# Expert rows by transposing loads, their ids by a second queue, and a rearranged last stage

## What was changed

- The rows of a tile are loaded by a transposing DMA into an eight-slot buffer, already turned; TensorE's transposes and ScalarE's copy are gone. A slot is loaded again when the up matmuls of its old tile are done.
- Ids and weights go into a small buffer of their own, loaded from ScalarE's queue four tiles ahead.
- SyncE loads the middle x of one batch after every eighth tile, into 16 buffers in place of four.
- In the last stage GpSimd adds two of the four outputs (three batches ahead), so that TensorE has three identity matmuls a batch, four in the last; ScalarE normalizes in place of VectorE, with a shift that GpSimd makes. Each partition reads and stores four consecutive tokens in place of four 128 tokens apart.
- The number of tiles is 143 in place of 144, and in the Mamba stage one small GpSimd step is issued a slot later.

```diff
-NT = TOKENS * TOPK // TILE + NE
+NT = (TOKENS * TOPK + NE * (TILE - 1)) // TILE
...
-                    if n == 8 and not early(b, 1):
+                    if n == 9 and not early(b, 1):
                         post_shift(b - 1)
...
                 if not early(t, RING):
-                    sp.wait_ge(y_out[u % 4], scattered(t - RING, u))
-                sp.dma_start(xr[:].bitcast(U32)[:, u], rows_d[bass.ds(row, TILE), :].rearrange(
-                    "(p s) c -> p s c", s=2)).then_inc(rows_in[u], 16)
+                    sp.wait_ge(u_ps, t - RING + 1)
+                sp.dma_start_transpose(
+                    xT[:, u], rows_d.bitcast(BF16)[bass.ds(row, TILE), 0:3 * DM]
+                    ).then_inc(rows_in[u], 16)
...
+            for t in range(NT):
+                tile(t, t % RING)
+                if t % RING == RING - 1 and t // RING < NB:
+                    combine.load_xm(sp, t // RING)
...
             def tile(t, u):
-                ids = xr[:].bitcast(U32)
+                pool.wait_ge(meta_in[u], 16 * (t // RING + 1))
+                pool.sem_inc(e_passed, 1)
                 for sx, y_ready in ((0, y0_ready), (1, y1_ready)):
...
-                        yk_d, bass.IndirectOffsetOnAxis(ap=ids[:, u, sx, ID:ID + 1],
+                        yk_d, bass.IndirectOffsetOnAxis(ap=meta[:, u, sx, 0:1],
...
-            def evac_x(t, u):
...
-                nc.scalar.activation(xT[:, u % 4], pX[u % 2][:, 0:3 * TILE], ACT.Copy
-                                     ).then_inc(xT_ready, 1)
+            def load_meta(t, u):
+                row = act.value_load(tab_r[0:1, bass.ds(t, 1)], min_val=0, max_val=NE * REGION)
+                if not early(t, RING):
+                    act.wait_ge(y_out[u % 4], scattered(t - RING, u))
+                act.dma_start(meta[:, u], rows_d[bass.ds(row, TILE), ID:WEIGHT + 1].rearrange(
+                    "(s p) c -> p s c", s=2)).then_inc(meta_in[u], 16)
...
-                if not late(t, LEAD):
-                    turn(t + LEAD, (u + LEAD) % RING)
...
+    def load_xm(self, sp, c):
+        sp.dma_start(self.xm[:, c], self.x1_d[c].rearrange("(p j) c -> p j c", p=P)
+                     ).then_inc(self.xm_in, 16)
...
+            sp.dma_start(self.yk[:, u].rearrange("p j k c -> p (j k c)"),
+                         self.yk_d[c * L * TOPK:(c + 1) * L * TOPK, :].rearrange(
+                             "(p r) c -> p (r c)", p=P)).then_inc(self.yk_in[u], 16)
+
+    def gpsimd(self, pool):
+        nc = self.nc
+
+        def pair(c):
+            u = c % self.SETS
+            pool.wait_ge(self.yk_in[u], 16 * (c // self.SETS + 1))
+            nc.gpsimd.tensor_tensor(self.yk[:, u, :, 0], self.yk[:, u, :, 0], self.yk[:, u, :, 1],
+                                    ALU.add).then_inc(self.pair_ready, 1)
+
+        def shift(c):
+            q = c % 2
+            pool.wait_ge(self.r_ready, c + 1)
...
+            nc.gpsimd.tensor_tensor(self.mr[:, q], self.mv[:, q, :, 0], self.rr[:, q], ALU.mult
+                                    ).then_inc(self.mr_made, 1)
+            pool.wait_ge(self.mr_made, c + 1)
+            nc.gpsimd.tensor_scalar(self.mr[:, q], self.mr[:, q], -1.0, None, ALU.mult
+                                    ).then_inc(self.mr_ready, 1)
+
+        for c in range(3):
+            pair(c)
+        for c in range(NB):
+            shift(c)
+            if c + 3 < NB - 1:
+                pair(c + 3)
...
             for k in range(TOPK):
...
+                if k != 1 or alone:
...
+        def normal(c):
+            u, q = c % self.SETS, c % 2
+            act.wait_ge(self.mr_ready, c + 1)
...
+                last = nc.scalar.activation(
+                    self.nrm[:, q, j], self.sums[u][:, j * DM:(j + 1) * DM], ACT.Identity,
+                    scale=self.rr[:, q, j:j + 1], bias=self.mr[:, q, j:j + 1])
```

More of the change, by code:

```diff
@@ L1410, in expert_phase @@
     RING = 8
-    LEAD, LAG = 2, 2
+    LAG, AHEAD = 2, 4
     with ExitStack() as ctx:
@@ L1421, in sem @@
             return ctx.enter_context(nc.semaphore(name))
-        xr = sb("xr", [P, RING, 2, ROW], BF16)
-        xT = sb("xT", [P, 4, 3 * TILE], BF16)
+        meta = sb("meta", [P, RING, 2, 2], U32)
+        xT = sb("xT", [P, RING, 3, TILE], BF16)
         sg = sb("sg", [P, 2, FH * TILE])
@@ L1433, in expert_phase @@
         pO = [bank(f"pO{i}") for i in range(2)]
-        pick_made, xT_ps, xT_ready, g_ps, u_ps = (
-            sem(n) for n in ("pick_made", "xT_ps", "xT_ready", "g_ps", "u_ps"))
+        pick_made, g_ps, u_ps = (sem(n) for n in ("pick_made", "g_ps", "u_ps"))
         u_ready, sg_ready, glu_ready, it_ready, o_ps, y0_ready, y1_ready, e_passed = (
@@ L1439, in expert_phase @@
         rows_in = [sem(f"rows_in{r}") for r in range(RING)]
+        meta_in = [sem(f"meta_in{r}") for r in range(RING)]
         y_out = [sem(f"y_out{q}") for q in range(4)]
@@ L1442, in expert_phase @@
                           [t[:].bitcast(F32) for t in pX] + [t[:] for t in pG], y_out,
-                          ((xT_ready, NT), (sg_ready, NT)))
+                          ((sg_ready, NT),))
         block = ctx.enter_context(nc.Block())
@@ L1468, in tile @@
                 if not early(t, RING):
-                    sp.wait_ge(y_out[u % 4], scattered(t - RING, u))
-                sp.dma_start(xr[:].bitcast(U32)[:, u], rows_d[bass.ds(row, TILE), :].rearrange(
-                    "(p s) c -> p s c", s=2)).then_inc(rows_in[u], 16)
-            schedule(sp, tile)
+                    sp.wait_ge(u_ps, t - RING + 1)
[6 more added lines that the diff above has]
+                    combine.load_xm(sp, t // RING)
             combine.sync(sp)
@@ L1497, in _ @@
             schedule(pool, tile)
+            combine.gpsimd(pool)
         @block.scalar
         def _(act):
-            def evac_x(t, u):
-                act.wait_ge(xT_ps, t + 1)
-                if not early(t, 4):
-                    act.wait_ge(u_ps, t - 3)
-                nc.scalar.activation(xT[:, u % 4], pX[u % 2][:, 0:3 * TILE], ACT.Copy
-                                     ).then_inc(xT_ready, 1)
+            def load_meta(t, u):
[4 more added lines that the diff above has]
+                    "(s p) c -> p s c", s=2)).then_inc(meta_in[u], 16)
             def evac_y(t, u):
                 act.wait_ge(o_ps, t + 1)
+                act.wait_ge(meta_in[u], 16 * (t // RING + 1))
                 if not early(t, 4):
                     act.wait_ge(y_out[u % 4], scattered(t - 4, (u - 4) % RING))
-                weight = xr[:].bitcast(F32)[:, u, :, WEIGHT]
+                weight = meta[:].bitcast(F32)[:, u, :, 1]
                 nc.scalar.activation(yo[:, u % 4, 0], pO[u % 2][:, 0:DM], ACT.Copy,
@@ L1530, in tile @@
                     evac_y(t - LAG, (u - LAG) % RING)
-                if not late(t, LEAD):
-                    evac_x(t + LEAD, (u + LEAD) % RING)
-            for t in range(LEAD):
-                evac_x(t, t)
+                if not late(t, AHEAD):
+                    load_meta(t + AHEAD, (u + AHEAD) % RING)
+            for t in range(AHEAD):
+                load_meta(t, t)
             schedule(act, tile)
@@ L1569, in evac_y @@
                 dve.wait_ge(y0_ready, t + 1)
+                dve.wait_ge(meta_in[u], 16 * (t // RING + 1))
                 if not early(t, 4):
@@ L1590, in _ @@
             mm = nc.tensor.matmul
[L1592 to L1604, removed]
             def expert_of(t):
@@ L1612, in gate_up @@
                 q = u % 2
-                pe.wait_ge(xT_ready, t + 1)
+                pe.wait_ge(rows_in[u], 16 * (t // RING + 1))
                 for m, (ps, done, left) in enumerate(((pG, g_ps, sg_ready), (pU, u_ps, u_ready))):
@@ L1621, in gate_up @@
                                       w_all[:, bass.ds(m * 4 * CW + (e * FH + h) * P, P)],
-                                      xT[:, u % 4, part * TILE:(part + 1) * TILE],
+                                      xT[:, u, part],
                                       start=(part == 0), stop=(part == 2))
@@ L1647, in tile @@
                     down(t - LAG, u % 2, held[u - LAG])
-                if not late(t, LEAD):
-                    turn(t + LEAD, (u + LEAD) % RING)
-            for t in range(LEAD):
-                turn(t, t)
             pe.wait_ge(pick_made, 4)
@@ L1676, in __init__ @@
         self.yk = sb("yk", [P, SETS, JT, TOPK, DM])
-        self.xm = sb("xm", [P, SETS, JT, DM])
+        self.xm = sb("xm", [P, NB, JT, DM])
         self.nrm = sb("nrm", [P, 2, JT, DM])
@@ L1681, in __init__ @@
         self.lnv, self.rr = sb("lnvc", [P, 2, JT]), sb("rrc", [P, 2, JT])
+        self.mr = sb("mrc", [P, 2, JT])
         self.yk_in = [sem(f"yk_in{q}") for q in range(SETS)]
-        self.xm_in = [sem(f"xm_in{q}") for q in range(SETS)]
+        self.xm_in = sem("xm_in")
         self.stored = [sem(f"cstored{q}") for q in range(2)]
[L1685 to L1704, removed]
-    def sync(self, sp):
[L1707 to L1727, removed]
```

(101 more changed lines are left out.)

## What the kernel has to compute

```python
x = x + _layernorm(attn(_layernorm(x)))               # the "middle x"
h = _layernorm(x).reshape(8192, 128)
top_v, top_i = top_k(h @ router_weight.T + router_bias, 4)   # 16 experts
probs = softmax(top_v)
gate = einsum('th,eih->eti', h, wg) + gate_bias       # 128 -> 256
up   = einsum('th,eih->eti', h, wu) + up_bias
glu  = minimum(gate, 7) * sigmoid(1.702 * minimum(gate, 7))
out_e = einsum('eti,ehi->eth', (clip(up, -7, 7) + 1) * glu, wd) + down_bias
x = x + _layernorm(sum over the 4 chosen e of probs * out_e)
```

## Where the time went without the edit

| what | value |
|---|---|
| time, median of 3 runs | 1741.92 us (1737.24 to 1745.84) |
| profiled execution, own time / span | 1744.99 us / 1742.9 us |
| busy: TensorE, VectorE, GpSimd, ScalarE | 83%, 84%, 70%, 61% of the span |
| expert rows' loads (144), KB each | 194.0 |
| expert outputs' loads (16), KB each | 1024.0 |
| middle x loads (16), KB each | 256.0 |

### One profiled run, no edit

How to read it: one execution, slowest core, us unless ns; L and a number is a source line. 1 busy time by engine, 2 the same in 40 slices (tenths; PEclk the granted TensorE clock), 3 DMA queues, 4 the chain that set the end, 5 groups by cost and what they waited for, 6 DMA issues and landing times. The chain is left out here.

```text
span 1742.9 us, 27420 instructions
## 1 busy us (share of the span) xinstructions
PE 1442.0 (83%) x7081; PEld 833.8 (48%) x7081; DVE 1466.3 (84%) x2122; ACT 1063.4 (61%) x2135; POOL 1222.2 (70%) x1044
## 2 busy tenths in 40 slices
PE   3688889888888898898888878772499999999966
PEld 1333334333333343343333333331399989999822
DVE  3799999999998999999999999895377777777747
ACT  2765765765766657668667576454366666766601
POOL 3165588888887888788888877887476767677700
PEclk9699999999998999999999999996699999999989
DMA  6122222232332222322322223124244444434387
GB/s 73 56 74 72 74 87 104 90 109 78 106 110 80 87 104 90 109 100 88 112 81 102 84 82 108 69 80 130 84 118 119 115 114 119 122 112 119 98 289 265
DMA packets 139304, 183.52 MB, mean 105 GB/s; under 512 B 47683, under 2 KB 113999, under 8 KB 130966
## 3 DMA queue, kind: packets, MB, share of 16 engines
q1 hardware_dynamic: 108054, 133.75, 24.7%
q0 software_dynamic: 21504, 42.26, 7.1%
q10 hardware_dynamic: 9600, 5.79, 1.1%
HBM read 127.21 MB, written 56.60 MB: 105 GB/s over the span
## 5 line engine op out<-in xcount | busy, mean ns | idle before, releaser
L759 POOL TENSOR_TENSOR hc<-hs_wd,cs_bd 128x1024 f32<-128x1024 f32 x256 | 604.7, 2364 | 92.6 <-DVE hs_wd L930 75.5
L930 DVE TENSOR_TENSOR_SCAN hs_wd<-dA,pD 128x1024 f32<-128x1024 f32 x256 | 585.0, 2285 | 7.8
L1247 PE MATMUL pY<-hc,ident 128*128 128x512 f32 x1024 | 505.3, 612 | 3.9 <-POOL hc L759 3.1
L1491 POOL DMA_INDIRECT expert_out<-yo,xr x288 | 288.2, 1001 | 128.1 <-issue 97.7
L919 DVE TENSOR_TENSOR pD<-du,pB 128x1024 f32<-128x1024 f32 x256 | 313.8, 1226 | 31.8 <-PE pB L1238 10.7
L809 POOL DMA_INDIRECT expert_rows<-rows,slu x224 | 236.7, 1057 | 79.7 <-issue 35.5
L1247 PEld LDWEIGHTS pY<-hc,ident 128*128 128x128 f32 x1024 | 198.0, 197 | 194.1 <-issue 180.9
L569 ACT ACTIVATE dA<-delta,a_neg 128x512 f32<-128x512 f32 x256 | 182.8, 714 | 135.5 <-DVE hs_wd L930 86.9
L1552 DVE TENSOR_SCALAR ut<-pU,bu 128x256 f32<-128x256 f32 x288 | 126.4, 479 | 111.0 <-PE pU L1620 110.5
L1238 PE MATMUL pB<-bcs,sel 96*128 96x512 bf16 x256 | 102.5, 401 | 95.5 <-DVE pD L919 95.1
L572 ACT ACTIVATE dA<-delta,a_neg 128x511 f32<-128x511 f32 x256 | 180.9, 707 | 0.0
(11 more groups left out here) (215 smaller groups left out, 2007.9 us busy)
## 6 DMA issues: line engine op xcount, KB each, us to landing
cs_bd<-c_rows SPq DMA_DIRECT2D x64, 1024.0 KB, 4.6
xr<-expert_rows SPq DMA_DIRECT2D x144, 194.0 KB
yk<-expert_out SPq DMA_DIRECT2D x16, 1024.0 KB, 8.7
expert_out<-yo,xr POOLq DMA_INDIRECT x288
xa<-in_L_attn_x_dram SPq DMA_DIRECT2D x16, 256.0 KB, 2.8
xb<-in_L_attn_x_dram SPq DMA_DIRECT2D x16, 256.0 KB, 3.3
x_mid<-x1s SPq DMA_DIRECT2D x16, 256.0 KB, 2.4
xm<-x_mid SPq DMA_DIRECT2D x16, 256.0 KB, 6.2
```

Of the source, the lines that this page charges most:

```text
L759: nc.gpsimd.tensor_tensor(hc[:, n % RING].rearrange("p (h l) -> p h l", h=HALF), hs[:, n % RING].rearrange("p (h l) -> p h l", h=HALF), cs ...
L930: nc.vector.tensor_tensor_scan(hs[:, n % RING], dA[:, n % RING], pD[:], 0.0, ALU.mult, ALU.add).then_inc(S["h_done"], 1)
L1247: last = mm(pY[:, h * L:(h + 1) * L], ident[:], hc[:, n % RING, h * L:(h + 1) * L], start=(n == 0), stop=(n == NS - 1))
L1491: nc.gpsimd.indirect_dma_start(yk_d, bass.IndirectOffsetOnAxis(ap=ids[:, u, sx, ID:ID + 1], axis=0), yo[:, u % 4, sx, :], None, bounds_che ...
```

## Measured

Change in run time: +0.77%.

The kernel became slower: 1753.3 us median (1747.06 to 1759.71, 20 runs) against 1739.0 us for the kernel before (1733.35 to 1755.82, 20 runs); the ratio is 1.0077, with a 95% interval of 1.0057 to 1.0097: a small loss, but clear of the noise. Ratios leave out executions over 1.5% above their kernel's fastest, which is one here, of 1746.84 us in the first experiment. The profiled execution took 1752.39 us, its span 1750.6 us.

A forecast was written before the change was run, and what follows sets the result against it. The prediction took TensorE, with GpSimd almost as full, to bound the expert stage and DMA loads the last stage. 1742 us less 17 in each gave 1708 us, range 1665 to 1745.

The forecast's parts named there:

- the expert stage: Expert tiles: 2.68 us a tile in place of 2.78, 143 tiles in place of 144, 17 us gained.
- the last stage: After the expert tiles: 14 us from moved middle x loads, perhaps 4 from longer runs, about 1 lost: 17 us gained.
- the Mamba stage's term: Mamba stage: no effect counted, since the change was said to act only in the expert tiles and the last stage.
- a small issue; it has room: Expert stage, ScalarE: loses its 0.81 us copy per tile, gains a small issue, and has room.
- middle x loads: Last stage: 16 loads of 262 KB move to the expert stage, 4.2 MB, 14 us at 291 GB/s.
- longer runs per partition: Last stage: longer runs per partition in the transfers give perhaps 4 us more.
- the chain's term: Last stage: the longer chain of additions and normalizations on GpSimd and ScalarE counts once, at the end, about 1 us.
- The rival that the prediction named first: Expert stage: serial transposing loads, 3.3 us each, make it 472 us, the kernel near 1797 us; 0.18 for any slower result.

The follow-up runs named there:

- the first experiment: The changed kernel with the small GpSimd step of the Mamba stage put back from slot 9 to slot 8: 1726.8 us, ratio 0.9937 to the kernel before.

## Review

### Why the prediction was wrong

The prediction said 1708 us: 17 us gained in the expert stage, 17 us in the last stage, and the Mamba stage unchanged. It did not mention the small GpSimd step that moves by one slot there. The measured time is 1753.3 us, against 1739.0 before.

**The main cause is that step.** A batch (one sequence) of the Mamba stage runs through 16 slots, and in each GpSimd makes a product of 2.36 us. Moved from slot 8 to slot 9, in the kernel before and alone, the step made that kernel 1.29% slower (1763.8 against 1741.6 us). Put back to slot 8 in the changed kernel, it gave 1726.8 us, 0.63% faster than before. At slot 8 GpSimd waited 3.4 us a batch for ScalarE there. At slot 9 that wait is gone, GpSimd runs closer behind VectorE, and in most batches its product of slot 13 starts 0.13 us ahead of the VectorE instruction that makes the next batch's delta. Delta then takes 3.32 us in place of 1.22. With the step left at slot 9 and only that product made to wait until delta and the instruction after it, du, were done, both took 1.22 us in every batch, the Mamba stage ended at 1221.2 us in place of 1259.7, and the kernel took 1714.2 us. The collision costs 3.0 us a batch, by 38.6 us over 13 batches. It was there already in 6 of 13 batches of the kernel before, and the change made it 13 of 13: seven more at 3.0 us are 21 us, and the stage grew by 18.9 us. That is larger than all that the other parts gained.

The mechanism fits what the Trainium skill states in "SBUF — State Buffer" (the section "SBUF: two separate sides", below its diagram): VectorE and GpSimd share a port pair as an exclusive lock, and a VectorE instruction with two SBUF inputs fully blocks against a GpSimd instruction that reads SBUF, if that one started first. The trace agrees: delta and du, each with two SBUF inputs, take 3.32 and 3.26 us beside the product, while the scan, which reads one input from PSUM, takes 2.28 us just beside a product too. One batch of the changed kernel fits less well: by the record delta began 0.21 us before the product, while a scatter of GpSimd was ending, and still took 3.66 us. That the two collide is shown by the run that kept them apart; that the port is the reason is argued.

**The step of the prediction that failed** is its first sentence, that the change acts in two stages, so that the Mamba stage's term was put at nothing without a reason; it measured +18.9 us. A wait was moved on an engine that had 3.4 us of idle time at that place, and in 7 of 13 batches of the kernel before GpSimd's product had stayed apart from delta and du.

**The expert stage** was forecast to gain 17 us, on the reasoning that GpSimd, almost as full as TensorE, would hand back most of what TensorE gains from the turns that leave, so that a tile would take 2.68 us in place of 2.78. The stage gained 2.7 us, about the one tile less, and the 2.7 us are not clear of the spread: one and the same expert stage took 411.8 to 416.6 us in three kernels. The direction was right, but the reason is another. TensorE did get 9% to spare, and where GpSimd waited for nothing a tile did come down to 2.63 us (74 of 106 tiles). But 32 of 106 tiles took 3.32 us, mostly because GpSimd waited for the half that ScalarE scales: 27.0 us in 41 waits, against 0.9 us before. What failed here, by the trace, is "a small issue; it has room", said of ScalarE: the issue is of the ids' load, which left within 0.3 us of an older scatter's landing in 77 of 106 tiles, and ScalarE's work stood behind it. With that load moved to SyncE's queue the stage took 417.0 us, no less, since the rows' loads then stood behind the same wait. With the second scatter of each tile left out, the stage fell from 411.8 to 368.0 us, so the scatters do set the pace. Whether by GpSimd's time or by their landing is open: a 0.23 us memset more on GpSimd per tile lengthened the stage by 2.6 to 7.4 us, where a packed GpSimd would have shown 14. No run loaded the ids without that wait.

**The last stage** was forecast to gain 17 us and gained 8.5: 14 us from the middle x loads that leave it, 4 us from longer runs per partition, for which there was no row, less 1 us for a longer chain at the end. The loads came out near the forecast, and the chain's term was mis-sized. The last load of expert outputs landed 56.1 us after the stage's start in place of 70.0, so 13.9 us sooner; from there to the end it took 19.1 us in place of 13.7, so 5.4 us more and not 1. Only 12 of the 16 middle x loads had lain in the stage, since 4 were issued ahead of it; the bytes in it fell from 24.14 to 21.01 MB, 10.9 us at the 287 GB/s of before. Up to the last landing the rate rose from 330 to 346 GB/s, and over the whole stage it did not (280 GB/s). A new wait came in: with two result buffers, VectorE waited 14.5 us in five places for stores that took 6.4 us to land, and sums, loads and GpSimd's steps stood behind it. Whether this wait is what cost the rest is not shown. No run took it away, and with the step put back alone it came to 6.1 us while the stage still took 73.7 us, against 75.2.

**The rival that the prediction named first**, transposing loads that run one after another at 3.3 us each and take longer than a tile, did not come true: they kept up with 40 tiles in 100 us when the second scatters were left out. The 3.3 us had no row behind it; the first eight loads went through SyncE's queue in 14.58 us, 1.8 us each.

The sum as measured in the profiles is 18.9 - 2.7 - 8.5 = +7.7 us.

### What to carry to other kernels

Price every line of a change, also the one that only moves a wait to a later slot: an engine that waits less runs ahead, and the question is which instruction of another engine it will now meet. Where two engines block each other, look at the longest duration of an instruction beside its median, by line: an instruction that takes 1.22 us in some batches and 3.32 in others is being held, and one wait on the engine with room (2.7 us idle a batch here) can give back more than the work that was removed. When the fullest engine is relieved, ask also what will stand in the queues of the others: a load of 0.4 us, issued by an engine that was 39% busy, held up that engine's work, by the trace, because it had to wait for a scatter to land.

### What the runs showed of the hardware

- A VectorE instruction of 1.22 us with two SBUF inputs, started 0.13 us behind a GpSimd product of 2.36 us, took 3.32 us; VectorE's scans and its multiplications by a PSUM operand, 256 of each, kept their 2.28 and 1.23 us in the same stage.
- The same program settles batch by batch into a free or a held pattern (held: VectorE's delta or du takes over 2 us beside GpSimd's product): of 13 batches 6 were held in one execution of the kernel before and 5, one after the other, with the step put back. Executions of the kernel before spread from 1733 to 1756 us. Different numbers of held batches could be part of that, but only profiled executions show their number, and the kernel whose product waits, with none held in its profile, spread from 1707 to 1723 us too.
- Eight transposing loads of 256 x 384 bfloat16 went through SyncE's queue in 14.58 us when none had to wait for a slot, 1.8 us each; with them, the 8-byte ids and weights and the middle x the DMA share of the expert stage rose from 0.42 to 0.65 at about the same rate (119 and 126 GB/s).
- Two indirect scatters on GpSimd follow each other with 0.30 us between them where nothing is waited for, and a memset of 0.23 us put in that place was followed by the next scatter after 0.17 us.
